# Inverse roots with operands in PSUM, paired statistics, two output banks and a 128-row bias product in a fused pair-layer kernel

## What was changed

- `third_order`, the two root iterations of `project`, goes from 7 to 8 operations. The variance, a product and a square lie in a PSUM bank of their own, so that no operation has two operands in SBUF. The bank comes from the ring of transposed groups, which goes from 3 to 2.
- `finish` uses the same `third_order` in place of three second-order steps. Its statistics are taken for two tiles at once (interleaved), so the combination of even and odd halves (`moments`) falls away: 12 operations for 6 rows in place of 17.
- The normalised row, which ScalarE writes, moves from PSUM to SBUF, and `ln_scale` moves to PSUM.
- The output product has two banks; row n waits for the reading of row n - 2.
- The product that adds `b_out` runs over 128 rows in place of 64; the added rows of `select` are zero.

```diff
--- before.py
+++ after.py
@@ -77,9 +77,8 @@
 
 RSQRT_BITS = float(0x5F3759DF)
 NEWTON_STEPS = 3
-ROOT_STEPS = 7
+ROOT_STEPS = 8
 FACTOR_STEPS = 2 + ROOT_STEPS
-MOMENT_STEPS = 5
 
 
 def wait(engine, semaphore, value):
@@ -88,35 +87,24 @@
         engine.wait_ge(semaphore, value)
 
 
-def moments(dve, stats, work, steps, base):
-
-    double_mean, total, square = work
-
-    dve.tensor_tensor(double_mean, stats[..., 1], stats[..., 4], ALU.subtract).then_inc(steps, 1)
-    dve.tensor_tensor(total, stats[..., 2], stats[..., 5], ALU.add).then_inc(steps, 1)
-    dve.wait_ge(steps, base + 1)
-    dve.scalar_tensor_tensor(square, double_mean, D / 4.0, double_mean, ALU.mult, ALU.mult)\
-        .then_inc(steps, 1)
-    dve.wait_ge(steps, base + 3)
-    dve.tensor_tensor(total, total, square, ALU.add).then_inc(steps, 1)
-    dve.tensor_tensor(double_mean, stats[..., 1], stats[..., 4], ALU.add).then_inc(steps, 1)
-
-
-def third_order(dve, term, root, variance, n):
-
+def third_order(dve, banked, root, weighted, n):
+
+    variance, product, square = banked
     if n == 0:
-        return dve.tensor_tensor(term, root, root, ALU.mult)
+        return dve.tensor_tensor(product, variance, root, ALU.mult)
     if n == 1:
-        return dve.tensor_tensor(term, term, variance, ALU.mult)
+        return dve.tensor_tensor(square, product, root, ALU.mult)
     if n == 2:
-        return dve.scalar_tensor_tensor(term, term, -10.0 / 3.0, term, ALU.add, ALU.mult)
+        return dve.tensor_tensor(weighted, square, root, ALU.mult)
     if n == 3:
-        return dve.scalar_tensor_tensor(root, term, 5.0, root, ALU.add, ALU.mult)
+        return dve.scalar_tensor_tensor(product, square, -10.0 / 3.0, weighted, ALU.add, ALU.mult)
     if n == 4:
-        return dve.tensor_tensor(term, root, root, ALU.mult)
+        return dve.scalar_tensor_tensor(root, root, 5.0, product, ALU.mult, ALU.add)
     if n == 5:
-        return dve.scalar_tensor_tensor(term, term, -27.0 / 1024.0, variance, ALU.mult, ALU.mult)
-    return dve.scalar_tensor_tensor(root, term, 9.0 / 16.0, root, ALU.add, ALU.mult)
+        return dve.tensor_tensor(product, variance, root, ALU.mult)
+    if n == 6:
+        return dve.scalar_tensor_tensor(square, product, -27.0 / 1024.0, root, ALU.mult, ALU.mult)
+    return dve.scalar_tensor_tensor(root, square, 9.0 / 16.0, root, ALU.add, ALU.mult)
 
 
 def bass_pair_layers(nc, z_all, z_rows, weights, columns, rows, out):
...
@@ -207,8 +196,7 @@
         z = [incoming[:, k * LOAD_G * GT * D:(k + 1) * LOAD_G * GT * D].rearrange("p (t d) -> p t d", d=D)
              for k in range(LOAD_RING)]
         stats = [sb(f"stats{k}", [P, tiles // 2, 6]) for k in range(STATS_RING)]
-        variance = sb("variance", [P, tiles])
-        term = sb("newton_term", [P, tiles])
+        weighted = sb("weighted_root", [P, tiles])
         rstd = [sb(f"rstd{k}", [P, tiles]) for k in range(STATS_RING)]
         zn = [sb(f"zn{k}", [P, GT, D]) for k in range(zn_ring)]
         zt_high = [sb(f"zt_high{k}", [D, GROUP], F32R) for k in range(zt_ring)]
@@ -219,7 +207,8 @@
         own_gates = [sb(f"own_gates{k}", [P, GT, 2 * D]) for k in range(OWN_SLOTS)]
         gated_b = [sb(f"gated_b{k}", [D, batch]) for k in range(BATCH_RING)]
         warm = sb("warm", [P, 1])
-        ps_zt = [ps(f"ps_zt{k}") for k in range(zt_ring)]
+        ps_zt = [ps(f"ps_zt{k}") for k in range(turned_ring)]
+        ps_factors = ps("ps_factors")
         ps_gate = [ps(f"ps_gate{k}") for k in range(gate_ring)]
         ps_lin = [ps(f"ps_lin{k}") for k in range(lin_ring)]
 
@@ -333,6 +322,9 @@
             start = (g % STATS_G) * GT
             return of[:, start:start + GT, 1:2]
 
+        banked = [ps_factors[:, k * tiles:(k + 1) * tiles] for k in range(3)]
+        variance = banked[0]
+
         def group_factors(g):
             start = (g % STATS_G) * GT
             return factors(g // STATS_G)[:, start:start + GT]
@@ -443,21 +435,21 @@
                 if n == 0:
                     dve.wait_ge(measured, (s + 1) * STATS_G * (GT // 2))
                     squares = stats[s % STATS_RING][:, :, 2:6:3]
-                    done = dve.tensor_scalar(variance[:].rearrange("p (m t) -> p m t", t=2), squares,
+                    done = dve.tensor_scalar(variance.rearrange("p (m t) -> p m t", t=2), squares,
                                              1.0 / D, EPS, ALU.mult, ALU.add)
                 elif n == 1:
                     wait_normed(dve, STATS_G * (s - STATS_RING + 1))
-                    done = dve.tensor_scalar(root.bitcast(I32), variance[:].bitcast(I32), -0.5, RSQRT_BITS,
+                    done = dve.tensor_scalar(root.bitcast(I32), variance.bitcast(I32), -0.5, RSQRT_BITS,
                                              ALU.mult, ALU.add)
                 else:
-                    done = third_order(dve, term[:], root, variance[:], n - 2)
+                    done = third_order(dve, banked, root, weighted[:], n - 2)
                 done.then_inc(factor_steps, 1)
 
             def low(g):
                 dve.wait_ge(high_done, g + 1)
 
                 wait_multiplied(dve, g + 1 - zt_ring)
-                dve.tensor_tensor(zt_low[g % zt_ring][:], ps_zt[g % zt_ring][:],
+                dve.tensor_tensor(zt_low[g % zt_ring][:], ps_zt[g % turned_ring][:],
                                   zt_high[g % zt_ring][:].bitcast(F32), ALU.subtract).then_inc(low_done, 1)
 
             def apply_gate(g):
@@ -558,7 +550,7 @@
                 act.wait_ge(transposed, g + 1)
 
                 wait_multiplied(act, g + 1 - zt_ring)
-                act.activation(zt_high[g % zt_ring][:], ps_zt[g % zt_ring][:], ACT.Identity).then_inc(high_done, 1)
+                act.activation(zt_high[g % zt_ring][:], ps_zt[g % turned_ring][:], ACT.Identity).then_inc(high_done, 1)
 
             def evacuate(g):
                 act.wait_ge(gate_multiplied, g + 1)
@@ -669,9 +661,9 @@
 
             def transpose(g):
                 wait_normed(pe, g + 1)
-                bank = ps_zt[g % zt_ring]
-
-                wait(pe, low_done, g + 1 - zt_ring)
+                bank = ps_zt[g % turned_ring]
+
+                wait(pe, low_done, g + 1 - turned_ring)
                 for t in range(GT):
                     last = pe.transpose(bank[:, t * P:(t + 1) * P], zn[g % zn_ring][:, t], const["identity"][:])
                 last.then_inc(transposed, 1)
...
@@ -894,8 +885,8 @@
         xt = sbs("fxt", [D, CR * L], CRING)
         s_sum = sbs("s_sum", [P, CT, D], CRING)
         result = sbs("result", [P, CT, D], CRING)
-        stats = sbs("fstats", [P, FT, 6], FRING)
-        work = [[sb(f"fwork{k}_{n}", [P, FT]) for n in range(3)] for k in range(FRING)]
+        stats = sbs("fstats", [P, FT // 2, 6], FRING)
+        weighted = sb("fweighted_root", [P, FT])
         rstd = sbs("frstd", [P, FT], FRING)
         shift = sbs("fshift", [P, FT], FRING)
         proj = sbs("proj", [P, L], 2)
@@ -912,13 +903,20 @@
         x_turned, x_root, x_term = (sb(n, [P, LB * ROWS_OWN]) for n in ("x_var_turned", "x_root", "x_term"))
 
 
-        bout_parts = sb("bout_parts", [2 * HALF, L], F32R)
-        select_rows = sb("select_rows", [2 * HALF, P])
-        select = sb("select", [2 * HALF, P], F32R)
-
-        ps_y, ps_g, ps_l, ps_o = (ps(f"ps_{n}") for n in ("y", "g", "l", "o"))
+        bout_parts = sb("bout_parts", [P, L], F32R)
+        select_rows = sb("select_rows", [P, P])
+        select = sb("select", [P, P], F32R)
+
+        ps_y, ps_g, ps_l = (ps(f"ps_{n}") for n in ("y", "g", "l"))
+        ps_o = [ps(f"ps_o{k}") for k in range(2)]
         ps_q = [ps(f"ps_q{k}") for k in range(2)]
-        normal = [ps(f"ps_normal{k}") for k in range(2)]
+        normal = sbs("normal", [P, L], 2)
+
+        of_vector = ps("ps_of_vector")
+        ln_scale = of_vector[:, 0:L]
+        banked = [of_vector[:, L + k * FT:L + (k + 1) * FT] for k in range(3)]
+        mean = of_vector[:, L + 3 * FT:L + 4 * FT]
+        turned_banks = of_vector, ps_o[1]
 
         z_loaded = [sem(f"fz_loaded{k}") for k in range(CRING)]
         bout_made = sem("bout_made")
...
@@ -1057,11 +1056,11 @@
                 pe.wait_ge(mixed_ready, n + 1)
                 pe.wait_ge(w_out_ready, n + 1)
 
-                wait(pe, summed, n)
-
-                pe.matmul(ps_o[:, 0:L], select[:], bout_parts[:], start=True, stop=False)
+                wait(pe, summed, n - 1)
+
+                pe.matmul(ps_o[n % 2][:, 0:L], select[:], bout_parts[:], start=True, stop=False)
                 for t in range(LB):
-                    last = pe.matmul(ps_o[:, t * D:(t + 1) * D], mixed[n % 2][:, t * P:(t + 1) * P],
+                    last = pe.matmul(ps_o[n % 2][:, t * D:(t + 1) * D], mixed[n % 2][:, t * P:(t + 1) * P],
                                      w_out[n % 2][:], start=False, stop=t == LB - 1)
                 last.then_inc(out_ready, 1)
 
...
@@ -1139,32 +1138,27 @@
 
         @block.vector
         def _(dve):
-            def sum_moments(f):
```

(78 more changed lines are left out.)

## The computation

```python
def layer0(z):                       # D = 128 channels, L = 384
    z_n = layernorm(z) * norm_g + norm_b
    a = (z_n @ Wa.T + ba) * sigmoid(z_n @ Wga.T + bga)
    b = (z_n @ Wb.T + bb) * sigmoid(z_n @ Wgb.T + bgb)
    x = einsum('bijd,bjkd->bikd', a, b)
    x = layernorm(x) * normo_g + normo_b
    return z + (x @ Wo.T + bo) * sigmoid(z_n @ Wgo.T + bgo)

def layer1(pair):
    left = pair @ (W_left + W_eq) + (b_left + b_eq)
    right_sum = sum(pair @ W_right + b_right, axis=2)
    out = left * right_sum * sigmoid(pair @ W_gate + b_gate)
    return layernorm(out @ W_out + b_out + pair) * ln_scale + ln_bias
```

## Where the time went without the edit

| | before |
|---|---|
| time, median of 3 runs | 1197.86 us (1194.3 to 1209.25) |
| profiled execution: span of the slowest core, core 3 | 1186.3 us |
| spans of the 8 cores in it | 1178.4 to 1186.3 us |
| median of die 0 / die 1 | 1183.2 us at clock 0.953 / 1180.8 us at 0.956 |
| PE busy | 981.8 us (83%) |
| DVE busy | 858.5 us (72%) |
| ACT busy | 769.1 us (65%) |
| POOL busy | 726.7 us (61%) |
| chain that ended last | PE 8%, DVE 7%, issue 2% |

### Profiler output for the unedited kernel

The page is one execution under the profiler, slowest core; times in us unless marked ns, Lnnn a source line. Parts: engine busy times, 40 slices in busy tenths (PEclk is TensorE's granted clock), DMA queues, the critical chain, the costliest instruction groups (busy, mean ns, idle before and its releaser), DMA issues. The chain is left out here.

```text
span 1186.3 us, 18746 instructions; the slowest of 8 cores (1178.4 to 1186.3 us)
## 1 busy us (share of the span) xinstructions
PE 981.8 (83%) x5114; PEld 714.5 (60%) x5114; DVE 858.5 (72%) x2074; ACT 769.1 (65%) x1651; POOL 726.7 (61%) x774
## 2 busy tenths in 40 slices
PE   4999999999999999999999976656665659989982
PEld 2888987777777777777777742222222237667661
DVE  6888889999999999999999830111111136999997
ACT  1777879889898898998989941222222214666664
POOL 3777747788787877878778841222222245677774
PEclk7999999999999999999999988898889869999997
DMA  9467678888888889888898869999999967266512
GB/s 275 137 201 192 188 188 222 252 266 245 273 243 249 260 249 275 246 249 264 247 277 243 227 217 333 322 322 330 321 324 322 326 222 250 80 213 214 192 75 107
DMA packets 85142, 285.93 MB, mean 241 GB/s; under 512 B 9264, under 2 KB 34352, under 8 KB 75952
## 3 DMA queue, kind: packets, MB, share of 16 engines
q1 hardware_dynamic: 85040, 284.73, 78.1%
HBM read 180.88 MB, written 103.81 MB: 240 GB/s over the span
## 5 line engine op out<-in xcount | busy, mean ns | idle before, releaser
L630 POOL TENSOR_TENSOR gated_b<-linear,gate 128x512 f32<-128x512 f32 x192 | 248.0, 1292 | 137.8 <-ACT linear L573 134.1
L861 PE MATMUL ps_x<-incoming,a_turned 128*48 128x384 f32 x768 | 161.9, 564 | 101.5 <-DMA incoming<-b_scratch 101.5
L433 DVE BATCH_NORM_STATS2 stats<-incoming 128x6 f32<-128x256 f32 x576 | 224.2, 424 | 1.7 <-DMA incoming<-z_all 1.7
L460 DVE TENSOR_TENSOR zt_low<-ps_zt,zt_high 128x512 fp32r<-128x512 f32 x288 | 196.6, 683 | 33.5 <-ACT zt_high L561 33.5
L613 POOL TENSOR_TENSOR zn<-incoming,rstd 128x384 f32<-128x384 f32 x252 | 205.1, 828 | 16.2 <-DVE rstd L119 16.1
L567 ACT ACTIVATE gate<-ps_gate,bgb_col 128x512 f32<-128x512 f32 x267 | 185.1, 693 | 41.0 <-PE ps_gate L684 33.8
L812 DVE TENSOR_TENSOR raw_weights<-ps_x,raw_weights 112x384 f32<-112x384 f32 x64 | 35.7, 558 | 223.3 <-ACT x_square L827 223.3
L837 POOL TENSOR_TENSOR square_sum<-square_sum,x_square 112x384 f32<-112x384 f32 x64 | 63.8, 997 | 197.5 <-ACT x_square L827 197.1
L561 ACT ACTIVATE zt_high<-ps_zt 128x512 fp32r<-128x512 f32 x288 | 173.0, 601 | 16.1 <-PE ps_zt L676 14.2
L861 PEld LDWEIGHTS ps_x<-incoming,a_turned 128*48 128x48 f32 x768 | 58.8, 136 | 204.3 <-issue 195.6
L676 PE MATMUL ps_zt<-identity,zn 128*128 128x128 f32 x1152 | 173.3, 273 | 7.7 <-POOL zn L624 7.7
(11 more groups left out here) (159 smaller groups left out, 1950.8 us busy)
## 6 DMA issues: line engine op xcount, KB each, us to landing
incoming<-z_all SPq DMA_DIRECT2D x144, 512.0 KB, 8.8
b_scratch<-gated_b SPq DMA_DIRECT2D x71, 1024.0 KB, 6.4
incoming<-b_scratch SPq DMA_DIRECT2D x122, 576.0 KB, 13.1
gate_scratch<-own_gates SPq DMA_DIRECT2D x36, 256.0 KB, 3.0
x_scratch<-x_out SPq DMA_DIRECT2D x128, 72.0 KB, 9.8
fxt<-x_scratch SPq DMA_DIRECT2D x12, 768.0 KB, 7.5
fgate<-gate_scratch SPq DMA_DIRECT2D x12, 768.0 KB, 9.0
fz<-z_rows SPq DMA_DIRECT2D x12, 768.0 KB, 9.9
```

Source lines behind the costliest of these rows:

```text
L433: dve.bn_stats(stats[s % STATS_RING][:, ((g % STATS_G) * GT + t) // 2, :], z_tiles(g)[:, t:t + 2].rearrange("p t c -> p c t")).then_inc(me ...
L460: dve.tensor_tensor(zt_low[g % zt_ring][:], ps_zt[g % zt_ring][:], zt_high[g % zt_ring][:].bitcast(F32), ALU.subtract).then_inc(low_done, 1)
L630: pool.tensor_tensor(to, linear[of_pool(g) % linear_slots][:], gate[g % gate_slots][:], ALU.mult)\
L861: last = pe.matmul(ps_x[m % x_ring][e * HALF_P:e * HALF_P + R, 0:L], at[:, n, d], b_raw[d % B_RING][:, n * L:(n + 1) * L], start=n == 0, s ...
```

## On the chip

Run time went down by 7.8%.

The kernel with the change takes 0.9221 of the time before, 95% interval 0.9138 to 0.9303: 7.8% faster. Its undisturbed runs took 1103.61 and 1103.9 us; two more, at 1188.49 and 1185.16 us with one die at a lower clock, raise its median to 1144.53 us and are left out of the ratio. The time before was 1196.08 us (median of 4 runs). The gain is about 93 us where I had forecast 40.

What follows compares the result with a forecast made beforehand. VectorE was taken to be at its limit in the projection and last stages, TensorE close behind, capping the gain. 20 + 15 + 8 = 43 us, 40 taken from 1197.9: 1158 us, 8 times in 10 between 1135 and 1183.

Steps and rivals of the forecast that it cites:

- VectorE is held up by GpSimd where its operands lie in SBUF: Projection: with at most one SBUF operand, about 75 us of VectorE's time go in 32 batches; last stage: about 30 us.
- The projection stage gives 20 us: Projection stage: TensorE waits 33 us for zt_low and gated_b, of which 20 us were expected back.
- The last stage gives 23 us, 15 of them by the second output bank and 8 by roots and bias product: Last stage: second output bank takes the 14.8 us wait for s_sum; roots and bias product bring about 8 us more.
- Two banks for transposed groups might cost up to 60 us: Projection: transpositions wait for low part of group two before; in about 100 of 288 groups, 60 us, kernel about 1215 us.

## Afterwards

### Why the forecast had the direction right and the size wrong

The main cause of the gain is the place of the operands of VectorE's inverse roots. With the projection's roots alone put back into SBUF, everything else as changed, the kernel took 1164.48 us, 0.9771 of the time before, against 0.9221 with the whole change: 5.5% of the time before, some 65 us of the 93. With the last stage's roots alone put back, that stage took 17.9 us longer. These are not shares of a plain sum: with its ten operations in SBUF the projection stage ended 10 us later than before the change.

**VectorE is held up by GpSimd where its operands lie in SBUF: right, with a size somewhat low.** I had put the operations on 36 values at 196 ns without the hold-up and forecast 75 us of VectorE's time back in the projection. They ran at 176 to 211 ns, and 91 us came back. The forecast's own figures give more than its 75 us: 2.5 us in 32 batches are 80 us, and ten operations of 196 ns in place of 4.74 us are 2.8 us a batch, 89 us. In the trace before, 186 of the 288 operations on 36 values took over 0.25 us, up to 1.29 us; each had begun while a GpSimd instruction ran and ended within 0.1 us of its end. After, 234 of 320 lie inside a GpSimd instruction and none takes over 0.22 us. This agrees with the Trainium skill, "SBUF — State Buffer", section "Who interferes with whom": a VectorE instruction with two SBUF inputs contends with a GpSimd instruction that reads SBUF, one with at most one such input and outside the two-port modes does not, and of two that contend the later one blocks fully. The first guess of the root, a `tensor_scalar` from SBUF to SBUF with one input, was held up too (642 ns before, 186 ns with its input in PSUM). The same section of the Trainium skill counts `tensor_scalar` among the operations that can enter a two-port mode and then contend.

**The projection stage gives 20 us: this step failed. It gave 58.** I had taken the 24.1 and 9.4 us that TensorE's matmuls were listed as waiting for VectorE as the ceiling of the gain, and cut it further. Those rows are too small. A matmul of 512 columns is drawn 0.39 us long but the next one starts 0.23 us behind it, so each stall hides in part under the drawn end of the last matmul. The weight loads (PEld) have no such tail. One stall in the kernel before (start us, duration us):

```profile
406.67 0.60 PE L676 MATMUL ps_zt<-identity,zn 128*128 128x128 f32 x4
407.03 0.48 PE L682 MATMUL ps_gate<-zt_high,b_low 128*128 128x512 f32 x1
...
408.51 0.60 PE L676 MATMUL ps_zt<-identity,zn 128*128 128x128 f32 x4
409.84 0.50 PE L682 MATMUL ps_gate<-zt_high,b_low 128*128 128x512 f32 x1 [0.73 <-DVE zt_low L460]
...
409.84 0.19 PEld L682 LDWEIGHTS ps_gate<-zt_high,b_low 128*128 128x128 f32 x1 [0.97 <-DVE zt_low L460]
```

Without a stall the product starts 0.36 us after its transpositions, so it was due at 408.87 us and came 0.97 us late: the weight load's figure, not the matmul's 0.73. These are the weight loads' waits between 30 and 700 us (us in total, times, longest us):

```profile
PEld ps_gate L682 <- DVE zt_low L460: 35.6, 53, 1.0
PEld ps_lin L682 <- DVE gated_b L467: 20.7, 26, 0.8
```

Together 56.3 us, close to the 58.1 us by which the stage shrank; with the operands in PSUM both rows are gone. The count of instructions says the same: 1068 TensorE instructions between 180 and 400 us before and 1202 after are 0.23 us a group, an estimated 58 us for 252 groups, while the busy time alone, 205.03 of 220 us, had room for only 7%. The 91 us given back to VectorE bought 58 because TensorE now sets the pace: it is busy 220.00 of 220 us, and its 1.83 us a group are what an unstalled group took before as well (1.84 us, from 405.19 to 407.03 us). ScalarE, at 217.90 us, leaves little room beyond that.

**The last stage gives 23 us, 15 of them by the second output bank and 8 by roots and bias product: the parts were wrong.** It gave 33.6 us. With one bank in place of two, the changed kernel kept its time (ratio 0.9224 against 0.9221): the 14.8 us wait for the sum showed VectorE being late, not a bank missing. A second bank alone in the kernel before was not run. With the roots of this stage put back into SBUF it took 17.9 us longer, and with the bias product over 64 rows 16.3 us longer. A lone 64-row product among 128-row ones costs TensorE 0.38 us, ahead of it and behind it. These two do not add to a fixed sum: the wide bias product alone, in the kernel before, brought 6.5 us (ratio 0.995), since TensorE then waited 23.9 us for VectorE in place of 14.8. Both engines stood near their limit, and relief of either pays in full only with the other. What the paired statistics, the shorter iteration and the moved rows brought was not measured apart; together, with this stage's roots in SBUF, they and the second bank took it from the 220.8 us of the wide bias product alone to 211.6 us.

**Two banks for transposed groups might cost up to 60 us: that did not happen.** The kernel before with two banks took 1.0012 of its time (0.9992 to 1.0032). A transposition did wait where it had not, but TensorE got through as many instructions: 1069 against 1068 between 180 and 400 us. In the changed kernel no transposition waits between 30 and 640 us.

### What to carry to other kernels

Read what TensorE loses to a late engine from its instructions per microsecond in a stretch, not from the matmuls' waits or the busy share. Its weight loads' waits come closer than the matmuls' where a load directly precedes its matmul, as in the projection (56.3 us for 58.1), but they can overshoot: with the last stage's roots in SBUF they came to 27.7 us at one product where the stage had grown by 17.9, and the matmuls' to 13.1. When VectorE and GpSimd both work from SBUF, look at the mean of VectorE's smallest operations: here one of 36 values at 848 ns was mostly waiting, and the same kind with one operand in PSUM took 176 to 193 ns. A wait at a full buffer names the engine that is late; before another buffer is added, ask whether that engine has time to spare. And keep a small product at the height of its neighbours where TensorE has no time to lose.

### What the hardware showed that I had not expected

- A single 64-row product between 128-row products costs as much before it as behind it: starts 0.17 us later on the way in and 0.21 us on the way out, though the product itself is drawn nearly as long (0.44 against 0.42 us).
- Which of the small operations is held up depends on the schedule: with the wide bias product alone in the kernel before, the first operation of the last stage's moments, itself unchanged, went from 228 to 637 ns on average.
